# The first chunk's steps 1 to 7 as seven half-size products instead of four quarters of full products, with weight sums made by accumulating DMAs

## What was changed

In the first chunk only step 0 is still done as four quarters. Steps 1 to 7 are done as the seven products, as in the other chunks, and so need their four weight sums at once. ScalarE writes the negative of a step's W11 into the place of T1 and the negative of its W22 into the place of T2. Then four DMAs issued by GpSimd, which add to what lies at their destination, make the sums: W12 from DRAM upon T1's place, T1 upon T2's place, T2 upon W11 (which makes T3), T2 upon W21 (which makes T4). They are stored to DRAM as before. The signs of T2 and of the left sum S2 are both turned, which leaves their product as it was. The left sums S1 to S4 of the first chunk are made by VectorE at the start, and VectorE makes the low part of W22 in steps 1 to 6 in place of GpSimd. The left sums of the second chunk are made in step 7.

The core of the diff:

```diff
PRODUCTS = 7
-A11, A12, S1, S2, S3, S4, A22 = range(7)
-A21 = S3
+A11, A12, S1, S2, S3, S4, A22, A21 = range(8)
+SUMS = (S1, S2, S3, S4)
 W11, W21, T1, T2, T3, W22, T4 = range(7)
 SPARE = {T1: 0, T2: 1, T3: 2, T4: 3}
 C11, C22, C12, C21 = range(4)
 RING = 4
 
 
 QUARTERS = 4
-OF_W11, OF_W21, OF_W12, OF_W22, OF_T2 = range(5)
-PLACE = {T1: OF_W12, T2: OF_T2, T3: OF_W11, T4: OF_W21}
+OF_W11, OF_W21, OF_W12, OF_W22, OF_T2, OF_X0, OF_X1 = range(7)
+PLACE = {W21: OF_W21, T4: OF_W21, T1: OF_W12, W22: OF_W22, T2: OF_T2}
+PLACE_OF_W11 = (OF_W11, OF_X0, OF_X1, OF_W11, OF_X1, OF_W11, OF_X1, OF_W11)
 LEFT_OF_QUARTER = ((A11, A21), (A12, A22), (A11, A21), (A12, A22))
 
-LEFT_ORDER = ((A11, A21, A12, A22), (A11, S1, S2, S3, A12, A22, S4), tuple(range(7)), tuple(range(7)))
-LOW_BY_POOL = ((), (S1, S2, A22, S4), (S4, A22), (S4, A22))
-LOW_BY_DVE = ((A11, A21, A12, A22), (A11, S3, A12), (A11, A12, S1, S2, S3), (A11, A12, S1, S2, S3))
+LEFT_ORDER = ((A11, A21, A12, A22, S1, S2, S4, S3),) + (tuple(range(7)),) * 3
+LOW_BY_POOL = ((S1, S2, S4, S3), (S4, A22), (S4, A22), (S4, A22))
+LOW_BY_DVE = ((A11, A21, A12, A22),) + ((A11, A12, S1, S2, S3),) * 3
...
-        slots = [*raw, x_raw[2]]
+        slots = [*raw, x_raw[2], x_raw[0], x_raw[1]]
...
+        def slot(m):
             if m < FIRST:
-                return 2
-            return 2 if m < EXPERT_RIGHTS and (m - FIRST) // PRODUCTS % STEPS == STEPS - 1 else 1
-
-
-        def slot(m):
-            return m % RING if m < FIRST else (m + OF_W22) % RING
-
-        came, heads = {}, [0]
-        loads = [0] * RING
+                return m
+            if m >= LOOP:
+                return (m - LOOP + OF_W12) % RING
+            S, j = step_of(m)
+            return PLACE_OF_W11[S] if j in (W11, T3) else PLACE[j]
+        def summed(m):
+            return FIRST <= m < LOOP and step_of(m)[1] in SPARE
+        def low_on_dve(m):
+            return FIRST <= m < operand(STEPS - 1, 0) and step_of(m)[1] == W22
...
+                b, at = PLACE_OF_W11[s] if j == T3 else PLACE[j], s * 4 + SPARE[j]
+                if s:
+                    sp.wait_ge(sum_in[j], sum_of(s))
+                else:
+                    sp.wait_ge(spare_made, spares(j))
+                sp.dma_start(spare[at * P:(at + 1) * P, :], flat(slots[b])).then_inc(spare_out[j], 16)
+            def free(s, j):
+                if s:
+                    wait_low(sp, operand(s, j))
+                sp.wait_ge(spare_out[j], spared(s))
...
+            of_x = {A11: first[:, :, upper], A21: first[:, :, lower], A12: second[:, :, upper], A22: second[:, :, lower]}
+            if c == 0:
+                made, more = x_raw[0][:, :, :], x_raw[1][:, :, :]
+                return {**of_x, S1: made[:, :, upper], S2: made[:, :, lower], S4: more[:, :, upper],
+                        S3: more[:, :, lower]}
+            made = x_raw[2][:, :, :]
+            return {**of_x, S1: made[:, :, upper], S2: made[:, :, lower], S4: of_x[A12], S3: of_x[A21]}
...
+            def add_up(S, j):
+                if j == T1:
+                    pool.wait_ge(w11_negated, S)
+                    at = S % PAIRS * 2 * HALVES + S // PAIRS + HALVES
+                    upon, term_in = PLACE[T1], we_rows[at * P:(at + 1) * P, 0:KQ * N]
+                if j == T2:
+                    pool.wait_ge(w22_negated, S)
+                    pool.wait_ge(sum_in[T1], sum_of(S))
+                    upon, term_in = PLACE[T2], flat(PLACE[T1])
+                if j == T3:
+                    wait_low(pool, operand(S, W11))
+                    pool.wait_ge(w11_negated, S)
+                    pool.wait_ge(sum_in[T2], sum_of(S))
+                    upon, term_in = PLACE_OF_W11[S], flat(PLACE[T2])
+                if j == T4:
+                    wait_low(pool, operand(S, W21))
+                    pool.wait_ge(sum_in[T2], sum_of(S))
+                    upon, term_in = PLACE[T4], flat(PLACE[T2])
+                pool.dma_start(flat(upon), term_in, accum_op=ALU.add).then_inc(sum_in[j], 16)
+            for m in range(FIRST):
+                right_lows(m)
+            for j in (S1, S2, S4):
+                left_lows(0, j)
+            add_up(1, T1)
+            right_lows(operand(1, W11))
+            add_up(1, T2)
+            right_lows(operand(1, W21))
+            left_lows(0, S3)
+            for S in range(1, STEPS):
+                add_up(S, T3)
+                add_up(S, T4)
+                right_lows(operand(S, T1))
+                right_lows(operand(S, T2))
+                right_lows(operand(S, T3))
+                if S + 1 < STEPS:
+                    add_up(S + 1, T1)
+                else:
+                    right_lows(operand(S, W22))
+                right_lows(operand(S, T4))
+                right_lows(operand(S + 1, W11))
+                if S + 1 < STEPS:
+                    add_up(S + 1, T2)
+                right_lows(operand(S + 1, W21))
...
+            def w11_negative(S):
+                act.wait_ge(raw_in[PLACE_OF_W11[S]], came[operand(S, W11)])
+                act.wait_ge(spare_out[T1], spared(S - 1))
+                if S == 1:
+                    act.wait_ge(spare_made, spares(T2))
+                else:
+                    wait_low(act, operand(S - 1, T1))
+                    act.wait_ge(sum_in[T2], sum_of(S - 1))
+                nc.scalar.activation(slots[PLACE[T1]][:, :, :], slots[PLACE_OF_W11[S]][:, :, :], ACT.Copy, scale=-1.0
+                                     ).then_inc(w11_negated, 1)
+            def w22_negative(S):
+                act.wait_ge(raw_in[PLACE[W22]], came[operand(S, W22)])
+                act.wait_ge(spare_out[T2], spared(S - 1))
+                if S == 1:
+                    act.wait_ge(spare_made, spares(T4))
+                else:
+                    wait_low(act, operand(S - 1, T2))
+                    act.wait_ge(sum_in[T3], sum_of(S - 1))
+                    act.wait_ge(sum_in[T4], sum_of(S - 1))
+                nc.scalar.activation(slots[PLACE[T2]][:, :, :], slots[PLACE[W22]][:, :, :], ACT.Copy, scale=-1.0
+                                     ).then_inc(w22_negated, 1)
...
+            def first_step():
+                for j in (S1, S2, S4):
+                    left_highs(0, j)
+                gate_exp(0)
+                for k in order[0]:
                     if k == C12:
-                        right_highs(operand(S + 1, 0))
-                        if edge:
-                            for j in (A11, S1, S2, S3):
-                                left_highs(1, j)
-                        right_highs(operand(S + 1, 1))
-                        if not edge:
-                            right_highs(operand(S + 1, 2))
-                    if edge and k == C22:
-                        right_highs(operand(S + 1, 2))
-                        left_highs(1, A12)
+                        right_highs(operand(1, W11))
+                        w11_negative(1)
+                        w22_negative(1)
+                        right_highs(operand(1, W21))
+                        left_highs(0, S3)
+                        right_highs(operand(1, T1))
                     for h in range(2):
-                        act.wait_ge(job_done, first_job(S, OF_W21 if k in (C11, C21) else OF_W22,
+                        act.wait_ge(job_done, first_job(OF_W21 if k in (C11, C21) else OF_W22,
                                                         h if k in (C11, C12) else 2 + h))
                         relu_of(first_banks[k][h])
-                if edge:
-                    left_highs(1, A22)
-                    right_highs(operand(S + 1, 3))
+                right_highs(operand(1, T2))
...
+                    if negatives:
+                        w11_negative(S + 1)
...
+                    if negatives:
+                        w22_negative(S + 1)
...
+                of, op = {S1: ((A21, A22), ALU.add), S2: ((A11, S1), ALU.subtract),
+                          S3: ((A21, A11), ALU.subtract), S4: ((A12, S2), ALU.add)}[j]
...
+                        wait_low(dve, operand(STEPS - 1, T2))
+                        dve.wait_ge(sum_in[T3], sum_of(STEPS - 1))
+                        dve.wait_ge(sum_in[T4], sum_of(STEPS - 1))
+                        dve.wait_ge(spare_out[T2], spared(STEPS - 1))
...
+                    dve.wait_ge(spare_made, spares(T1))
+                    nc.vector.tensor_tensor(t2, w12, w22, ALU.subtract).then_inc(spare_made, 1)
...
+            def w22_lows(S):
+                m = operand(S, W22)
+                dve.wait_ge(high_made, high(m, 0))
+                nc.vector.tensor_tensor(right_low[m % RING][:, :, :], slots[slot(m)][:, :, :],
+                                        right_high[m % RING][:, :, :].bitcast(F32), ALU.subtract).then_inc(low_by_dve, 1)
...
+                if 1 <= S < STEPS - 1:
+                    w22_lows(S)
+                if 0 < c < CHUNKS - 1 and s in (4, 5, 6):
                     x_sum(c + 1, S1 + s - 4)
+                if edge and c == 0:
```

(134 more changed lines are left out.)

168 lines of the change are left out of this document (79 added, 89 removed).

## The computation

```python
def _L0_rec_ref(x, We, Wg, Wt1, Wt2):
    B, D, H, E, T, HT = (512, 1024, 1024, 8, 4, 512)
    expert_out = jax.nn.relu(jnp.einsum('bd,ehd->bhe', x, We))
    gate = jax.nn.softmax(jnp.einsum('bd,ted->bet', x, Wg), axis=1)
    gated = jnp.einsum('bhe,bet->bht', expert_out, gate)
    h1 = jax.nn.relu(jnp.einsum('bht,tkh->bkt', gated, Wt1))
    out = jnp.einsum('bkt,tk->bt', h1, Wt2)
    return out
# r_x is (2048, 1024); We (8, 1024, 1024); Wg (4, 8, 1024); Wt1 (4, 512, 1024); Wt2 (4, 512)
```

## Where the time went without the edit

| what | before |
|---|---|
| time, median of 3 runs | 1672.12 us (1670.98 to 1672.16) |
| time of the profiled execution | 1672.83 us |
| span of that execution | 1671.0 us |
| granted TensorE clock, mean | 0.994 |
| PE, matmul busy | 1645.8 us (98%), 7288 matmuls |
| DVE busy | 1170.5 us (70%) |
| ACT busy | 708.7 us (42%) |
| POOL busy | 1005.6 us (60%) |
| DMA, mean over the span | 197 GB/s |

### Its profile

How to read it: one execution, slowest core, us unless ns; L and a number is a source line. 1 busy time by engine, 2 the same in 40 slices (tenths; PEclk the granted TensorE clock), 3 DMA queues, 4 the chain that set the end, 5 groups by cost and what they waited for, 6 DMA issues and landing times.

```text
span 1671.0 us, 18914 instructions
## 1 busy us (share of the span) xinstructions
PE 1645.8 (98%) x7288; PEld 1364.2 (82%) x7288; DVE 1170.5 (70%) x1579; ACT 708.7 (42%) x820; POOL 1005.6 (60%) x276
## 2 busy tenths in 40 slices
PE   7999999998999999999999999999999999999999
PEld 6888888877888888888888887888888888888887
DVE  5777757795766777966667796766677968667551
ACT  3322222242655556545555554555555423222220
POOL 5444444456888888788888888888888512010000
PEclk9999999998999999999999999999999999999999
DMA  6565655566556855376676556658856696433320
GB/s 217 194 247 192 247 215 202 201 251 242 186 199 240 294 199 200 123 298 207 231 273 222 191 193 238 212 181 276 300 183 199 168 241 156 113 89 101 101 63 2
DMA packets 112826, 329.62 MB, mean 197 GB/s; under 512 B 9184, under 2 KB 76896, under 8 KB 77152
## 3 DMA queue, kind: packets, MB, share of 16 engines
q1 hardware_dynamic: 112736, 328.40, 58.4%
HBM read 261.23 MB, written 67.14 MB: 197 GB/s over the span
## 4 chain that ended last, share of the span: by engine, by line
PE 74%; DVE 4%; issue 2%; DMA 1%; ACT 0%; DVEq 0%
PE bank_b L607 13%; PE bank_b L609 13%; PE bank_b L611 13%; PE bank_e L607 7%; PE bank_e L609 7%; PE bank_e L611 7%; PE bank_a L607 4%; PE bank_a L609 4%; PE bank_a L611 4%; DVE gated L846 2%; DMA blocks<-gated 1%; DVE left_low L792 0%; PE bank_b L666 0%; PE bank_b L668 0%; DVE raw L798 0%
## 5 line engine op out<-in xcount | busy, mean ns | idle before, releaser
L436 POOL TENSOR_TENSOR right_low<-raw,right_high 128x2048 fp32r<-128x2048 f32 (+1 forms) x261 | 983.7, 3792 | 486.1 <-ACT right_high L453 485.7
L607 PE MATMUL bank_b<-right_high,left_high 128*128 128x512 f32 x1280 | 498.3, 389 | 0.0
L611 PE MATMUL bank_b<-right_high,left_low 128*128 128x512 f32 x1280 | 498.0, 389 | 0.0
L609 PE MATMUL bank_b<-right_low,left_high 128*128 128x512 f32 x1280 | 497.9, 389 | 0.0
L453 ACT ACTIVATE right_high<-raw 128x2048 fp32r<-128x2048 f32 (+1 forms) x261 | 402.0, 1563 | 147.3 <-DMA raw<-we 99.0
L611 PEld LDWEIGHTS bank_b<-right_high,left_low 128*128 128x128 f32 x1280 | 240.3, 188 | 50.0
L607 PEld LDWEIGHTS bank_b<-right_high,left_high 128*128 128x128 f32 x1280 | 240.3, 188 | 50.0
L609 PEld LDWEIGHTS bank_b<-right_low,left_high 128*128 128x128 f32 x1280 | 240.4, 188 | 49.6
L607 PE MATMUL bank_e<-right_high,left_high 128*128 128x512 f32 x640 | 249.1, 389 | 0.0
L609 PE MATMUL bank_e<-right_low,left_high 128*128 128x512 f32 x640 | 249.0, 389 | 0.0
L611 PE MATMUL bank_e<-right_high,left_low 128*128 128x512 f32 x640 | 249.0, 389 | 0.0
(11 more groups left out here) (55 smaller groups left out, 1163.0 us busy)
## 6 DMA issues: line engine op xcount, KB each, us to landing
raw<-we SPq DMA_DIRECT2D x103, 1024.0 KB, 5.5
raw<-spare SPq DMA_DIRECT2D x96, 1024.0 KB, 4.8
blocks<-gated SPq DMA_DIRECT2D x32, 1024.0 KB, 9.3
x_raw<-blocks SPq DMA_DIRECT2D x256, 128.0 KB, 2.9
spare<-raw SPq DMA_DIRECT2D x24, 1024.0 KB, 9.1
spare<-x_raw SPq DMA_DIRECT2D x8, 1024.0 KB, 8.5
raw<-wt SPq DMA_DIRECT2D x32, 256.0 KB, 5.9
x_raw<-x SPq DMA_DIRECT2D x6, 1024.0 KB, 9.4
```

Source lines behind the costliest of these rows:

```text
L436: nc.gpsimd.tensor_tensor(right_low[b][:, k, :], raw[slot(m)][:, k, :], right_high[b][:, k, :].bitcast(F32), ALU.subtract).then_inc(low_ma ...
L607: nc.tensor.matmul(bank[:, :], lhs_high[:, k, :], right_high[b][:, k, :], start=opens and k == 0, stop=False, skip_group_check=not opens)
L609: nc.tensor.matmul(bank[:, :], lhs_high[:, k, :], right_low[b][:, k, :], start=False, stop=False, skip_group_check=not opens)
L611: last = nc.tensor.matmul(bank[:, :], lhs_low[:, k, :], right_high[b][:, k, :], start=False, stop=k == KQ - 1, skip_group_check=not opens)
```

## Forecast, written ahead of the run

The prediction took TensorE to bound the first chunk, with the DMA chain near the limit. Its terms, -37.8 - 4 + 7 + 10 = -25 us, gave 1647 us, between 1628 and 1698, with chance 0.62 for faster.

## Timing with the edit

The kernel now needs 1.5% more time.

The changed kernel takes 1695.97 us (median of 4 runs, 1694.62 to 1698.74), the kernel before 1671.55 us beside it. The ratio is 1.0153, with a 95% interval of 1.0137 to 1.0169: it is slower by 24 us. The profiled execution has a span of 1693.4 us, with 7120 matmuls instead of 7288.

What follows compares the result with a forecast made beforehand.

Steps and rivals of the forecast that it cites:

- TensorE's work: 7 x 24 matmuls: First chunk, seven steps: 24 fewer matmuls a step at 0.225 us each take 37.8 us off TensorE's path to the end.
- steps 1 to 7 longer than TensorE's work: First chunk: accumulating DMAs landing in near 10 us make steps about 39 us, 1 us over TensorE's, so 7 us added.
- start, to the first product of step 1: Start of the kernel: step 1's sums can't run ahead, so an estimated 10 us of waiting is added.
- step 7 and the crossing: Crossing into the second chunk: some 10 us were lost there; between like steps an estimated 4 us come back.
- a chain of four dependent transfers on GpSimd's queue: Each step: T1 to T2, T2 to T3, then T3's parts; fits in 37.8 us if a DMA takes up to 9.7 us.
- the strongest way to the other side: Accumulating DMAs take 12 us each, steps last 44.7 us, kernel ends at 1688 us; slower had a chance of 0.33.
- VectorE does not bind: VectorE loses four sums of 2.3 us a step and gains less or as much, so it sets no limit.

## Looking back

### Why the prediction was wrong

The prediction said 1647 us, faster, in a range of 1628 to 1698 us; the kernel took 1696 us, slower by 24 us. The main cause: an accumulating transfer holds the DMA engines twice as long as a plain one, and a step's eleven transfers then need more time of the engines than TensorE needs for the step. The time lies in the range, but on the side that was not forecast. In the changed kernel 24.09 MB of accumulating transfers took 47.4% of the engines' time between 90 and 345 us and 48.24 MB of plain ones 48.2%, 5.26 and 2.67 us of all 16 engines for one transfer of 1 MB. Seven plain ones and four accumulating ones are 18.7 + 21.0 = 39.7 us, over TensorE's 38.1 us, before the gated tiles and the next rows come on top; six steps need about 254 us of the engines (an estimate: six times 39.7, and six more plain transfers) and took 258.9 us, where TensorE needs 228.5. With the same transfers made plain, so that nothing is added, the kernel took 1660.9 us and undisturbed steps 38.1 us.

Point by point, measured to the first product of step 9, where both kernels are in the same rhythm again (the last matmul of its first half starts at 426.18 us before and at 449.10 us after, 22.9 us apart; the spans differ by 22.4 us at the end). A step is measured from that matmul to the same one of the next step.

What TensorE alone needs is taken from the run without the additions: 38.08 us for 168 matmuls, 0.2267 us each, so 43.5 us for the 192 of a step before and 2.7 us for a job of 12. Before, the last matmul of step 0 started at 60.79 us, so that a first half of a product behind it would have its last matmul at 63.5 us; after, that of step 1 starts at 85.39 us.

| term | predicted | measured |
|---|---|---|
| TensorE's work: 7 x 24 matmuls | -37.8 us | -38.1 us (43.5 to 38.1 us a step) |
| steps 1 to 7 longer than TensorE's work | +7 us | +30.4 us for the first six (258.9 less 6 x 38.1) |
| start, to the first product of step 1 | +10 us | +21.9 us |
| step 7 and the crossing | -4 us | +8.8 us |
| sum | -25 us | +23.0 us |

- **The matmuls saved: right.** 168 matmuls fewer at 0.227 us each are 38.1 us.
- **What limits a step: wrong, and this is the step that failed.** The prediction built a chain of four dependent transfers on GpSimd's queue, with three latencies of about 10 us, and gave the doubled reads and the seven plain transfers beside them only the strongest way to the other side, as 12 us for each landing and 44.7 us a step. The steps did last 43.1 us on average, and the prediction's own sum for the chain (three landings and 8.7 us) comes to 43.4 us with the 11.6 us that the 22 accumulating transfers took by the medians of their kinds. So the number agrees with the chain, but by luck: full engines make the landings long. With every sum made to add weights from DRAM, so that none waits for another, and W22 in two places, six steps still took 255.3 us beside 258.9 us; the transfers landed later instead. With most of the stores left out, and the accumulating transfers and their chain kept, undisturbed steps took 38.1 us and the kernel 1670.6 us. The share of the DMA engines, which the prediction never added up for a step, is the bound: it went from 0.57 to 0.95. A second place for W22 alone gained nothing either (1700.9 us). The profile before would have given the sum as an estimate: a share of 0.57 for 211 GB/s over 45 us is 2.7 us of the engines for each MB, 2.8 us for a transfer, and with an accumulating one counted twice, seven and four are 15 x 2.8 = 42 us a step, over TensorE's 37.8.
- **The Trainium skill on the adding.** "DMA: Bandwidth & Descriptors", section "SDMA does more than copy", says that the engines have units in the data stream that reduce two streams elementwise. In this trace an addition costs 1.97 times a plain transfer, as it would if the reading of two streams set the price; which part of the engine is full, no run here shows.
- **The start: direction right, size half of the 21.9 us.** Step 0 ended 13.2 us later (near 61.2 us before, 74.4 us after), and step 1's first product 8.7 us later than it would have from there. Four left sums and then the weight sums stood ahead of the gate parts in VectorE's queue. But with the left sums behind the gates step 0 ran through and the kernel took 1702.4 us, because the load of step 1's first weights waits for those sums to leave its buffer (52.9 us instead of 44.0). With ScalarE's ReLUs of step 0 ahead of the high part of T1, the first product came 5.5 us earlier and the end not at all (1697.3 us). The transfers of step 1 can't begin until room is made, and from then on the DMA engines are nearly full (a share of 0.91 from 45 to 90 us, 0.95 from 90 to 360 us), so most of a delay there is not made up.
- **Why the left sums were slow.** Each took 3.3 to 3.4 us while GpSimd made low parts without a break, and 1.22 us where such a sum ran shortest. In the kernel before, a weight sum of twice the size took 4.47 us beside GpSimd and 2.29 us just after GpSimd had ended. The Trainium skill, "SBUF — State Buffer", section "Who interferes with whom", says that a VectorE instruction with two inputs in SBUF contends with a GpSimd instruction that reads SBUF; the trace agrees (3.4 us beside it, 1.22 us at best).
- **Step 7 and the crossing into the second chunk: wrong in sum.** 4 us were to come back because like steps meet. Between the first products of steps 8 and 9, 6.6 us did come back (58.0 us before, 51.4 us after). But between those of steps 7 and 8 the changed kernel took 53.4 us, 15.3 us more than TensorE's work, where the kernel before kept TensorE's pace (43.5 us). The first three left sums of the second chunk, made in step 7 by both kernels, now took 11.4 us in a row on VectorE, 8.9 us of them in the chain of waits, and TensorE paused 11.9 us; before, they took 3.6 us. With the additions left out the same stretch took 48.1 us, still 10.0 us over TensorE's work, with a pause of 8.1 us behind the same left sums (13.3 us). So two thirds of the loss there are no matter of the additions.
- **VectorE does not bind: right in the steps** (165.6 us busy of 270), wrong at the start and in step 7.

### What to carry to other kernels

Before work is moved to the DMA engines, add up their time for one period as for any other engine, at the price of each kind: here 2.67 us of all 16 engines for a plain transfer of 1 MB and 5.26 us for one that adds. A share of 0.57 looks like room. But a step had eight plain transfers (four loads and four stores, 21.4 us) and now has seven plain ones and four that add (39.7 us), in a period that was to fall from 43.5 to 38.1 us. When a chain of waits is made of transfers, take away its dependence and its bytes one at a time: the same long landings come from a chain and from full engines, and another buffer can mend only the chain.

### What the runs showed of the hardware that was not expected

- An accumulating transfer of 1 MB, issued by GpSimd, cost 5.26 us of all 16 engines and landed after 8.5 to 13.2 us in the median of its kinds; the same transfer without the addition, on the same queue, cost 2.66 us.
- GpSimd itself paid little for them: 0.9 to 1.3 us for each issue, four in a step.
- TensorE's clock fell when TensorE had paused: in 45 to 90 us, with 124 matmuls in place of 200, the mean granted clock was 0.78, a mix of its two levels (2.4 and 1.2 GHz). With the left sums moved it made no matmul between 70 and 80 us, and the row of that stretch has 0.50, the lower level.
